# Probabilities by values in single precision: four heads at once in 32-column tiles of TensorE

**Trace summary.** How to read it: one execution, slowest core, us unless ns; L and a number is a source line. 1 busy time by engine, 2 the same in 40 slices (tenths; PEclk the granted TensorE clock), 3 DMA queues, 4 the chain that set the end, 5 groups by cost and what they waited for, 6 DMA issues and landing times.

```text
span 2798.5 us, 38721 instructions
## 1 busy us (share of the span) xinstructions
PE 2719.5 (97%) x13314; PEld 2283.4 (82%) x13314; DVE 1694.9 (61%) x3624; ACT 1288.5 (46%) x2982; POOL 836.7 (30%) x995
## 2 busy tenths in 40 slices
PE   7999999999968999999999999999999999999998
PEld 6888888888856788888888888888888888888886
DVE  5888888888887888887533333543333354333334
ACT  5888777877864454454322222322222232222221
POOL 2443344334453344343311111231111132111112
PEclk9999999999988999999999999999999999999999
DMA  8567565756726656556544343364343345343341
GB/s 236 146 163 184 171 174 147 200 158 164 211 76 243 238 200 223 209 202 242 196 182 187 136 190 149 135 252 177 137 189 149 137 196 202 138 197 139 140 194 50
DMA packets 143092, 493.58 MB, mean 176 GB/s; under 512 B 11568, under 2 KB 48560, under 8 KB 118320
## 3 DMA queue, kind: packets, MB, share of 16 engines
q1 hardware_dynamic: 142896, 491.11, 51.1%
HBM read 356.84 MB, written 134.22 MB: 175 GB/s over the span
## 4 chain that ended last, share of the span: by engine, by line
PE 67%; DVE 2%; issue 1%; ACT 1%; POOL 0%; DMA 0%; SPq 0%; POOLq 0%; ACTq 0%; DVEq 0%
PE bank L1063 22%; PE bank L1064 22%; PE bank L1065 22%; DMA scale<-up_scales 0%; DVE bstats L1509 0%; DVE acc L1452 0%; PE bank L436 0%; ACT probs L570 0%; ACT pT_h L519 0%; DVE pT_l L622 0%; DVE probs L693 0%; DVE wd L1441 0%; DVE bits L1415 0%; DVE hid L1471 0%; DVE bits L1412 0%
## 5 line engine op out<-in xcount | busy, mean ns | idle before, releaser
L1671 POOL TENSOR_TENSOR inter_l<-hid,inter_h 128x512 fp32r<-128x512 f32 x256 | 337.6, 1319 | 1368.6 <-ACT inter_h L1193 1368.6
L1452 DVE TENSOR_TENSOR acc<-acc,bank 128x512 f32<-128x512 f32 x512 | 350.5, 686 | 331.0 <-PE bank L1065 324.1
L1063 PE MATMUL bank<-wd,inter_h 128*128 128x512 f32 x1024 | 399.9, 391 | 4.5 <-DVE acc L1452 4.5
L765 POOL TENSOR_SCALAR probs<-probs,row_inv 128x128 f32<-128x128 f32 (+3 forms) x512 | 264.5, 536 | 451.3 <-DVE row_inv L682 451.3
L1065 PE MATMUL bank<-wd,inter_l 128*128 128x512 f32 x1024 | 399.4, 390 | 0.0
L1064 PE MATMUL bank<-wd,inter_h 128*128 128x512 f32 x1024 | 399.3, 390 | 0.0
L1471 DVE TENSOR_TENSOR hid<-hid,bank 128x512 f32<-128x512 f32 x192 | 132.0, 687 | 401.5 <-PE bank L1065 399.9
L1063 PE MATMUL bank<-bx_h,wg 128*128 128x512 f32 x896 | 350.4, 391 | 8.5 <-DVE wg L1436 5.7
L1063 PE MATMUL bank<-bx_h,wu 128*128 128x512 f32 x896 | 349.9, 391 | 0.9 <-DVE wu L1436 0.9
L1065 PE MATMUL bank<-bx_h,wg 128*128 128x512 f32 x896 | 349.7, 390 | 0.0
L1064 PE MATMUL bank<-bx_l,wu 128*128 128x512 f32 x896 | 349.7, 390 | 0.0
(11 more groups left out here) (147 smaller groups left out, 5061.6 us busy)
## 6 DMA issues: line engine op xcount, KB each, us to landing
wg<-w_scratch SPq DMA_DIRECT2D x48, 1792.0 KB, 8.8
wu<-w_scratch SPq DMA_DIRECT2D x48, 1792.0 KB, 12.8
wd<-w_scratch SPq DMA_DIRECT2D x48, 1024.0 KB, 4.9
q_st<-qk_scratch SPq DMA_DIRECT2D x128, 256.0 KB, 4.9
k_st<-qk_scratch SPq DMA_DIRECT2D x128, 256.0 KB, 6.9
w_scratch<-wg SPq DMA_DIRECT2D x16, 1792.0 KB, 9.7
w_scratch<-wu SPq DMA_DIRECT2D x16, 1792.0 KB, 6.0
qk_scratch<-q_stage SPq DMA_DIRECT2D x32, 512.0 KB, 2.7
```

Of the source, the lines that this page charges most:

```text
L765: pool.tensor_scalar(p, p, row_inv[:, h % 4, k:k + 1], 1.0, ALU.mult, ALU.mult).then_inc(norm_done, 1)
L1063: pe.matmul(out, a(0), b(0), start=start, stop=False, skip_group_check=True)
L1452: dve.tensor_tensor(a, a, d_bank[n % 2][:, :], ALU.add).then_inc(d_added, 1)
L1671: pool.tensor_tensor(inter[1][:, m, t, :], hid[:, 2 * m + t, :], f32(inter[0][:, m, t, :]), ALU.subtract).then_inc(inter_split, 1)
```

**Starting point.**

| | before |
|---|---|
| median of three runs (range) | 2801.69 us (2799.63 to 2803.47) |
| the profiled execution | 2800.28 us, span 2798.5 us, mean granted clock 0.992 |
| TensorE, busy share of the span | 97% |
| VectorE / ScalarE / GpSimd, busy share | 61% / 46% / 30% |
| VectorE / ScalarE in the stretch from 400 to 700 us (all attention) | 254.38 / 239.59 us of 300 |

**Computes.**

```python
scores = jnp.einsum('bhqd,bhkd->bhqk', q, k) * scale
scores = jnp.where(causal, scores, jnp.finfo(scores.dtype).min)
probs = jax.nn.softmax(scores, axis=-1)
attn = jnp.einsum('bhqk,bhkd->bhqd', probs, v)
attn = jnp.transpose(attn, (0, 2, 1, 3)).reshape(B, S, H)
return jnp.einsum('bsh,oh->bso', attn, w_o)
```

**Modification.** The probabilities are no longer split into parts: one fp32 tile pT holds the transposed probabilities of four heads. The values are stored once, unsplit and unpadded, as fp32. After every fourth head the products of all four heads are made together, as fp32 matmuls with 32 weight columns each, at column positions 0, 32, 64 and 96 of the array, into the four 32-partition strips of one bank. The bank of pieces 0 and 2 of the transposes is copied out by VectorE alone, that of pieces 1 and 3 by ScalarE alone; each bank has a semaphore of its own. The values are moved by VectorE alone, the addition of high and low rows (a_sum) and its copy (lo_part) are gone, and the output of attention is split into parts straight from the bank. The last piece multiplies 128 columns, where before it was widened to 256. The setting to zero of the padded tiles by GpSimd is gone.

```diff
@@ -40,9 +40,8 @@
 PCOL = [0, 128, 384, 768]
 
 
-TCOL = [0, 512, 896, 1280]
+TCOL = [0, 512, 896, 1152]
 PW = 1280
-TW = 1408
 FULL_RATE = 256
 STORED_CREDIT = 16
...
+
+    pT = plan("pT", [P, 4, PW], F32)
+    plan.at += 4096
     probs = plan("probs", [P, 4, PW], F32)
-
-    pT_h = plan("pT_h", [P, TW], F32R)
-    pT_l = plan("pT_l", [P, TW], F32R)
-    lo_part = plan("lo_part", [64, SEQ], F32)
...
+    def t_writable(use):
+        return use // 2 + 1
+
+    def t_taken(use):
+        return use // 2 + 2
...
@@ -431,27 +429,27 @@
             def transpose_probs(use, count, h, k):
                 if k == 0:
                     pe.wait_ge(norm_done, count * TT + TT)
-                pe.wait_ge(t_free, use + 1)
+                pe.wait_ge(t_free[k % 2], t_writable(use))
                 for i in range(k, TT):
                     last = pe.transpose(t_bank[k % 2][:, (i - k) * P:(i - k + 1) * P],
                                         probs[:, h % 4, PCOL[i] + k * P:PCOL[i] + (k + 1) * P], ident[:])
                 last.then_inc(t_done, 1)
 
-            def values(use, h, k):
-
-
-                pe.wait_ge(t_free, use + 3)
-                n = max(SEQ - k * P, FULL_RATE)
-                out = o_bank[h // 2 % 2][:, SEQ - n:SEQ]
-                col = TCOL[k] + SEQ - k * P - n
-                pe.matmul(out, v_pad[:, k, h, :], pT_h[:, col:col + n],
-                          start=(h % 2 == 0 and k == 0), stop=False, skip_group_check=True)
-                pe.matmul(out, v_pad[:, k, h, :], pT_l[:, col:col + n],
-                          start=False, stop=(h % 2 == 1 and k == TT - 1), skip_group_check=True).then_inc(pv_done, 1)
+            def values(use, count, c, k):
+
+                if k == 0 and count >= 2:
+                    pe.wait_ge(a_split, count - 1)
+                pe.wait_ge(t_free[k % 2], t_taken(use))
+                n = SEQ - k * P
+                for j in range(4):
+                    last = pe.matmul(o_bank[c % 2][HD * j:HD * j + HD, k * P:SEQ], v_rows[:, k, 4 * c + j, :],
+                                     pT[:, j, TCOL[k]:TCOL[k] + n], start=k == 0, stop=k == TT - 1,
+                                     skip_group_check=True, tile_position=(0, HD * j))
+                last.then_inc(pv_done, 1)
 
             def transpose_x1(use, t):
 
-                pe.wait_ge(t_free, use + 1)
+                pe.wait_ge(t_free[t % 2], t_writable(use))
                 for c in range(KC):
                     first = c // 2 * 256 + c % 2
                     last = pe.transpose(t_bank[t % 2][:, c * P:(c + 1) * P], y[:, t, first:first + 255:2], ident[:])
@@ -491,16 +489,8 @@
                             if s == NEXT_SLOT:
                                 pe.wait_ge(x_split, b * KC + (KC + 1 + c))
                             project(base + use, use % 2, kind, n, c)
-                        if v_head:
-                            if v_head[1] % 2 == 0 and k == 0:
-
-                                if s >= LAG_PV:
-                                    pe.wait_ge(o_free, b * 8 + ((s - LAG_PV) // 2 + 1))
-                                else:
-                                    pe.wait_ge(o_free, b * 8 - ((LAG_PV - s) // 2 - 1))
-                            use = (t_use(b, s - 1, k, cur, prev) if s else
-                                   t_use(b - 1, SLOTS - 1, k, True, b > 1))
-                            values(use, v_head[1], k)
+                        if v_head and v_head[1] % 4 == 3:
+                            values(t_use(b, s - 1, k, cur, prev), v_head[0] // 4, v_head[1] // 4, k)
                         if t_head:
                             transpose_probs(t_use(b, s, k, cur, prev), *t_head, k)
                     for t in x1T_tiles(s, cur):
...
@@ -569,46 +552,37 @@
                             p = probs[:, h % 4, PCOL[k]:PCOL[k] + n]
                             act.activation(p, p, ACT.Exp, bias=neg_max[:, h % 4, k:k + 1], scale=-1.0,
                                            accum_out=row_sum[:, h % 4, k:k + 1]).then_inc(exp_done, 1)
-                        if t_head:
+                        if t_head and k % 2:
+                            count, h = t_head
                             n = SEQ - k * P
                             act.wait_ge(t_done, t_use(b, s, k, cur, prev) + 1)
-                            if v_head:
-                                act.wait_ge(pv_done, v_head[0] * TT + (k + 1))
-                            copy(pT_h[:, TCOL[k]:TCOL[k] + n], t_bank[k % 2][:, 0:n]).then_inc(t_high, 1)
-                        if k == 0 and pair:
-
-                            count, p = pair
-                            act.wait_ge(pv_done, count * (2 * TT) + 2 * TT)
-                            act.wait_ge(o_free, count + 2)
-                            copy(lo_part[:, :], o_bank[p % 2][64:P, :]).then_inc(o_low, 1)
+                            if count >= 4:
+                                act.wait_ge(pv_done, (count // 4 - 1) * TT + k + 1)
+                            copy(pT[:, h % 4, TCOL[k]:TCOL[k] + n], t_bank[1][:, 0:n]).then_inc(t_free[1], 1)
                         if k == 1 and OUT_SLOT <= s < NEXT_SLOT and nxt:
                             if s == OUT_SLOT:
 
...
-                        act.wait_ge(o_free, count * 2 + 4)
+                        act.wait_ge(pv_done, (count + 1) * TT)
                         if c == 0 and prev:
 
                             act.wait_ge(proj_done, base + uses_before(NEXT_SLOT, cur, prev, nxt))
-                        copy(a_h[:, c, :], a_sum[:, :]).then_inc(a_high, 1)
...
                 else:
+                    dve.wait_ge(proj_done, use + 1)
                     first = HEADS // 2 if kind == "v_second" else 0
-                    v = proj_bank[parity][:, 0:HID // 2].rearrange("p (g e d) -> p e g d", e=2, d=HD)
-                    dst = v_pad[:, n, first:first + HEADS // 2, :].rearrange("p (g e) n -> p e g n", e=2)
-                    low(dst[:, 0, :, 64:64 + HD], v[:, 0, :, :], f32(dst[:, 0, :, 0:HD]))
-                    low(dst[:, 1, :, 64 + HD:P], v[:, 1, :, :], f32(dst[:, 1, :, HD:2 * HD])).then_inc(proj_free, 1)
+                    v = proj_bank[parity][:, 0:HID // 2].rearrange("p (h d) -> p h d", d=HD)
+                    dve.tensor_copy(v_rows[:, n, first:first + HEADS // 2, :], v).then_inc(proj_free, 1)
 
...
@@ -693,25 +665,23 @@
                             dve.tensor_tensor_reduce(
                                 probs[:, s % 4, PCOL[k]:PCOL[k] + n], s_bank[k % 2][:, 0:n], mask[:, SEQ - n:SEQ],
                                 -SCALE, 3.0e38, ALU.add, ALU.min, neg_max[:, s % 4, k:k + 1]).then_inc(s_masked, 1)
-                        if t_head:
+                        if t_head and k % 2 == 0:
+                            count, h = t_head
                             n = SEQ - k * P
-                            dve.wait_ge(t_high, t_use(b, s, k, cur, prev) + 1)
-                            low(pT_l[:, TCOL[k]:TCOL[k] + n], t_bank[k % 2][:, 0:n],
-                                f32(pT_h[:, TCOL[k]:TCOL[k] + n])).then_inc(t_free, 1)
-                        if k == 0 and pair:
-                            count, p = pair
-                            dve.wait_ge(o_low, count + 1)
-                            if p % 2 == 0 and (p or prev):
-
-                                dve.wait_ge(a_split, (b * GROUPS + p // 2) if s >= LAG_PAIR else (b * GROUPS - (GROUPS - p // 2)))
-                            r = 64 * (p % 2)
-                            dve.tensor_tensor(a_sum[r:r + 64, :], o_bank[p % 2][0:64, :], lo_part[:, :],
-                                              ALU.add).then_inc(o_free, 1)
+                            dve.wait_ge(t_done, t_use(b, s, k, cur, prev) + 1)
+                            if count >= 4:
+                                dve.wait_ge(pv_done, (count // 4 - 1) * TT + k + 1)
+                            dve.tensor_copy(pT[:, h % 4, TCOL[k]:TCOL[k] + n], t_bank[0][:, 0:n]).then_inc(t_free[0], 1)
                         for kind, n, use, high in split_after(todo, s, k):
                             if kind == "out":
                                 add_residual(b, base + use, use % 2, n)
                             else:
-                                project_low(high_base(b) + high, use % 2, kind, n)
+
+                                if kind == "v_second" and n == 0 and prev:
+                                    dve.wait_ge(pv_done, b * (GROUPS * TT))
...
                         count, c = group
                         dve.wait_ge(a_high, count + 1)
-                        low(a_l[:, c, :], a_sum[:, :], f32(a_h[:, c, :])).then_inc(a_split, 1)
+                        low(a_l[:, c, :], o_bank[c % 2][:, :], f32(a_h[:, c, :])).then_inc(a_split, 1)
                     if s == NEXT_SLOT - 1 and prev:
                         dve.wait_ge(y_agg, b * TT)
                         dve.tensor_scalar(var_eps[:, :], mean_var[:, :, 1], EPS, None, ALU.add).then_inc(var_done, 1)
...
```

(96 more changed lines are left out.)

**Forecast.** The prediction took TensorE to bound attention, with the feed-forward phase unchanged. Its terms summed as 2801.7 - 80 + 5 = about 2726 us, range 2695 to 2790 us.

**Effect.** The edit saved 2.2% of the run time.

The kernel after took 2738.0 us (median of four runs, 2737.07 to 2739.32), the kernel before 2800.71 us (four runs, 2799.63 to 2803.47). The ratio is 0.9775 with a 95% interval from 0.9758 to 0.9792: 62.7 us faster. The profiled execution has a span of 2735.6 us.

What follows compares the result with a forecast made beforehand.

Steps and rivals of the forecast that it cites:

- TensorE bounds attention, so its time for probabilities by values counts first: Attention alone: TensorE busy 295.14 of 300 us; probabilities by values take it 5.1 us per four heads before.
- The four column tiles overlap: Probabilities by values: four 32-column tiles run at the same time, 2.3 us for four heads instead of 9.2 us.
- No overlap: Probabilities by values: four heads take 9.2 us instead of 5.1, 131 us more, about 2930 us; chance of slower 0.17.
- A single-precision product costs four passes: Matmuls of probabilities by values: bounds one pass and four products of high and low parts; four taken.
- Four heads cost 2.3 to 3 us after: TensorE's probabilities by values, overlap somewhat imperfect: 2.1 to 2.8 us less for each of 32 groups, 67 to 90 us.
- the 80 us of the sum: TensorE's saving in probabilities by values over 32 groups, put at 67 to 90 us and entered as 80.
- the 5 us given back for waits: Attention: loss from VectorE running dry and TensorE barely slower than VectorE between bursts, some 5 to 10 us, entered as 5.
- The other engines don't take the gain back: Attention: VectorE drops 250.6 us of subtractions and copies three fifths of the transposed columns; ScalarE keeps two fifths.
- the vanished second wait: Transpose banks in attention: the waits for two engines in a row per bank fall away; no size given.
- VectorE runs dry during the burst, 5 to 10 us: Attention: work comes as a burst in every fourth slot, leaving VectorE without work; some 5 to 10 us given back.

**Why the prediction was right, and where a term was off.**

**The main cause.** The change made the kernel 62.7 us faster (2800.71 to 2738.0 us), because it took about 66 us of work from TensorE, which was the full engine of attention (5.12 us for probabilities by values of four heads before, 3.07 us after, 32 times), and at the same time lightened VectorE and ScalarE and gave each transpose bank to one of them, without which most of the gain would not have come out. Three runs show that both halves are needed: with the copy by ScalarE and then VectorE put back alone, and TensorE's work as after, only 20.2 us were left; with TensorE's time put back alone (repeated score matmuls, about 74 us, some 8 us more than was taken), only 11.1 us; and the kernel before with its 82 us of matmuls for the low part of the probabilities left out gained only 39.3 us. 20.2 and 11.1 us are together half of 62.7 us: neither half gives the gain by itself.

**"TensorE bounds attention, so its time for probabilities by values counts first": right, but not the whole.** Before, TensorE was busy 590.34 of 600 us in the steady stretch from 100 to 700 us, and with its time put back it is busy 597.42 us and the gain is gone but for 11.1 us. Yet a microsecond off TensorE is not a microsecond off the kernel: in the kernel before, without the matmuls of the low part, less than half of the 82 us came out. TensorE works in the order written and has two banks each for scores and transposes; when it gets quicker, it arrives at banks that are not yet free (its wait for masked scores rose from 4.7 to 13.1 us there). VectorE need not be full for that: with the two-engine copy put back it was busy 478 of 600 us, and TensorE stood idle for 31 us.

**"The four column tiles overlap": right.** The same matmuls in another order, head by head, cost 2.36 us per head, 9.44 us for four, and the kernel took 2959.73 us. All sixteen in one burst take 2.38 us, as long as one head alone: a factor of 9.44 / 2.38 = 3.97. No overlap was the prediction's strongest way to the slower side (9.2 us per four heads, 2930 us), and its price was about right: the order of the loop alone decides between 2738 and 2960 us. The Trainium skill ("TensorE: Matmul & The Clock Gate", section "Part 3: Packing small matmuls — row/col tiling") says that such tiles run concurrently and gives 2.38 times for three column tiles; the runs here agree for fp32 and four tiles, with 3.97 times in one burst and 9.44 / 3.07 = 3.07 times in bursts of four.

**"A single-precision product costs four passes": held by the rate.** In the kernel after, pieces of 512, 384, 256 and 128 columns give 1.70 ns per column for four heads at once, against 0.45 ns for a matmul of one pass (0.23 us for 512 columns): a factor of 3.8. The Trainium skill ("FP8 and Floating Point Precision", section "TensorE Precision Notes") speaks of 4 passes for true FP32, and the measured rate agrees with that.

**"Four heads cost 2.3 to 3 us after": the mis-sized term.** It was worked out from the columns, with something added for imperfect overlap. What comes on top is a fixed 0.22 us for each burst, and the change makes four of them per four heads: 3.07 us, just above the end of that range. The saving is 5.12 - 3.07 = 2.05 us x 32 = 66 us and not the 80 us of the sum. These 14 us are more than the distance from the predicted 2726 us to the measured 2738 us; in place of the 5 us given back for waits only about 3 us are missing (66 - 62.7), which is the rest. In the steady part the saving came out in full: 8.7 us were gained per sequence, 4 x 2.05 = 8.2 us of them by it and the rest by less idle time of TensorE (9.7 us before and 5.7 us after of 600). At the end of attention, where TensorE was idle for three tenths of the time already before, only 4.5 us came out of each of the last two intervals. There the granted clock was lower too, 0.81 from 700 to 780 us after against 0.89 from 760 to 840 us before; how much of the missing gain is the clock was not separated.

**"The other engines don't take the gain back": right for the change, for the reason given.** VectorE did lose its subtractions (250.6 us), and ScalarE the copies of 512 and 256 columns: in the steady stretch VectorE fell from 509.25 to 442.06 us busy of 600 and ScalarE from 479.29 to 370.20 us. How much hung on it was not seen: putting back only the load costs 18.3 us, and the longer hand-over through two engines another 24.2 us, each known to some 6 or 7 us. The prediction named the vanished second wait in one short sentence and gave it no price; it was worth about as much as the load.

**"VectorE runs dry during the burst, 5 to 10 us": smaller in the change, but real.** With four bursts of 0.44 to 1.09 us TensorE stayed full (594.28 of 600 us). With one burst of 2.38 us its own work falls by 0.69 us x 32 = 22 us, and the kernel took 2737.6 us, the same as with four bursts. The 22 us went into waits, TensorE's idle time rising from 5.7 to 21.4 us in the steady stretch, and into the clock behind them: after a wait of 2.43 us one burst ran at a granted clock of 0.50 and took 4.05 us.

**What to carry to other kernels.**

A full engine can be the limit and the others at 80 to 85% can still be the next limit right behind it, as here: before pricing a saving on the full engine, ask which bank or buffer it will then find not yet free, and whether one engine or two in a row have to hand it back. Matmuls with 32 weight columns paid here only when neighbours in the queue go to different column positions (2738 us against 2960 us), so the loop over the positions belongs innermost. One longer burst in place of four saved the fixed cost of three, but the time came back in waits: see what the other engines have to do meanwhile, and count what TensorE's clock loses behind a wait.

**What the runs showed of the hardware.**

- Four fp32 matmuls at column positions 0, 32, 64 and 96 take the time of one: 2.38 us for four heads of 1280 columns, 2.36 us for one.
- A burst of such matmuls between full-width ones costs about 0.2 us over its streaming time, whether it has 4 or 16 matmuls (0.22 us with 4; 2.38 us - 1280 x 1.70 ns = 0.20 us with 16). Which part of it is on the way in and which on the way out was not separated; the first record starts 0.10 us later than the pace of the matmuls ahead would have it.
- The four transposes of a piece took 0.42 us right behind such a burst (399.89 to 400.31 us) and 0.36 us in the kernel before.
- With all sixteen matmuls in one burst, one burst came after 2.43 us of idle TensorE; the granted clock was 0.50 (1.2 GHz) inside it and the burst took 4.05 us instead of 2.36 us.
- The granted clock fell to 0.76 to 0.86 of full in the stretches from 700 to 780 us of the kernel after, in which TensorE was busy 13 to 16 of 20 us, and was 1.00 from 100 to 700 us.
